# Batches 1 to 3 of a fused decoder layer: heads projected two ahead, the next group's first two in this group's last slots

### What does this kernel compute?

```python
def _attention(h, wq, bq, wk, bk, wv, bv, wo, bo):      # 16 heads of 128
    q = (h @ wq + bq); k = (h @ wk + bk); v = (h @ wv + bv)     # split into heads
    q = q * cos + _rotate_half(q) * sin
    k = k * cos + _rotate_half(k) * sin
    scores = jnp.einsum('bhqd,bhkd->bhqk', q, k) / math.sqrt(HD)
    scores = jnp.where(causal[None, None], scores, jnp.finfo(jnp.float32).min)
    probs = jax.nn.softmax(scores, axis=-1)
    out = jnp.einsum('bhqk,bhkd->bhqd', probs, v)
    return out @ wo + bo

x = _layernorm(x + rwkv_attention(x))                # time mixing with a scan over tokens
x = _layernorm(x + graph_mixing(ctx_512, x))         # keeps the top 153 of 512 similarities of each row
x = _layernorm(x + ffn(x))                           # ffn: a = _attention(layernorm(x)), then a mixture of 4 experts
```

### Which lines change?

In batches 1 to 3 head n + 2 is projected in the slot of head n, so slots 2 and 3 project heads 0 and 1 of the next group; a group begins with three of its four value tiles instead of two heads. A quarter of such a projection comes behind the transposes. The values are weighed one slot later, behind the next head's scores. In groups 0 to 2 the output projection moves behind the last slot; in group 3, where no head is left to project, it fills slots 2 and 3. The weights of q and k of a group are loaded in eight DMAs, one for each head and matrix, instead of two. On VectorE the key's cosines of head n + 1 stand between the maxima and the normalising of head n, and one round of the search stands in each slot there, slot 3 too, where the reciprocal of the scan (inverse) already was. Rounds and halvings in a batch are as many as before. One copy on ScalarE takes the place of two for the second bank of transposes, in all batches.

```diff
-    return ("start", "weighed0", "weighed1", "weighed2", "weighed3", "out")
+    return ("values0", "values1", "slot1", "slot2", "out0", "out1")
...
         return 1, (1, 1, 1, 0), (1, 1, 1, 2), 1
-    if g == 0:
-        return 0, (1, 1, 1, 0), (0, 1, 0, 1), 0
-    return 1, (1, 1, 1, 0), (1, 1, 1, 1), 1
+    return (0 if g == 0 else 3), (1, 1, 1, 1), (0, 0, 0, 1 if g == 0 else 2), 0
...
-        PT = [PrPT[:, P * o:P * (o + TC - j)] for j, o in enumerate((10, 14, 17, 19))]
+        PT = [PrPT[:, P * o:P * (o + TC - j)] for j, o in enumerate((10, 14, 18, 17))]
+        PT13 = PrPT[:, P * 14:P * 18]
...
+            def load_heads(b, g, heads):
+                for hh in heads:
+                    cols = slice(hh * P, (hh + 1) * P)
+                    for a in range(2):
+                        sp.wait_ge(s_QK, 8 * (NG * b + g - 1) + 8 + 2 * hh + a + 1)
+                        sp.dma_start(w2[:, a, :, :, cols].bitcast(F32), w_d[g, 1 + a][:, :, :, cols]).then_inc(s_wqk_head[hh], 16)
                 for g in range(1, NG):
+                    if b > 0:
+                        load_heads(b, g, (0, 1))
                     load_set(b, g, 0)
                     if b > 0 and g == 1:
                         store_out(b - 1)
-                    for i in range(1, 3):
-                        load_set(b, g, i)
+                    if b > 0:
+                        load_heads(b, g, (2, 3))
+                    else:
+                        for i in range(1, 3):
+                            load_set(b, g, i)
                     if more:
...
-                nc.scalar.copy(PT[1], ps[:, SB, 0:3 * P])
-                nc.scalar.copy(PT[3], ps[:, SB, 3 * P:T]).then_inc(s_PT, 1)
+                nc.scalar.copy(PT13, ps[:, SB, :]).then_inc(s_PT, 1)
                 act.wait_ge(s_T, 3 * n + 3)
                 nc.scalar.copy(PT[2], ps[:, SC, 0:2 * P]).then_inc(s_PT, 1)
...
+            def slots_of_group(b, g, more):
+                G = b * NG + g
+                at = counts(b, g)
+                def values_out(t):
+                    act.wait_ge(s_V, 4 * G + 4 + t + 1)
+                    nc.scalar.copy(Vg[:, t, :], ps[:, PJ + t, :]).then_inc(s_Ve, 1)
+                if g == 0:
+                    for hh in range(2):
+                        swapped(G, g, hh, 0)
+                        swapped(G, g, hh, 1)
+                values_out(0)
+                if "values0" in at:
+                    count(b + 1)
+                values_out(1)
+                if more:
+                    exponentials(4 * b + 4 + g)
+                if "values1" in at:
+                    count(b + 1)
+                values_out(2)
+                for hh in range(GH):
+                    m, n = 4 * g + hh, 4 * G + hh
+                    G2, g2, h2 = (G, g, hh + 2) if hh < 2 else (G + 1, g + 1, hh - 2)
+                    exps(n)
+                    if hh == 0:
+                        values_out(3)
+                    else:
+                        ot_out(n - 1, g, hh - 1)
+                    if f"slot{hh}" in at:
+                        count(b + 1)
+                    if m + 2 < HEADS:
+                        swapped(G2, g2, h2, 0)
+                    pt_out(n)
+                    if m + 2 < HEADS:
+                        swapped(G2, g2, h2, 1)
+                if "out0" in at:
+                    count(b + 1)
+                ot_out(4 * G + 3, g, 3)
+                if "out1" in at:
+                    count(b + 1)
...
+            def slots_of_group(b, g, more):
+                G, k = b * NG + g, b + 1
+                START, BEFORE, AFTER, _ = rounds(b, g)
+                at = counts(b, g)
+                if g == 0:
+                    rotate(G, g, 0, 0)
+                    rotate(G, g, 0, 1)
+                    moments(h)
+                if more:
+                    exponents(4 * k + g)
+                if g == 0:
+                    rotate(G, g, 1, 0)
+                    rotate(G, g, 1, 1)
+                for i in range(2):
+                    search(k, START - START // 2 if i == 0 else START // 2)
+                    if f"values{i}" in at:
+                        decide(k)
+                for hh in range(GH):
+                    m, n = 4 * g + hh, 4 * G + hh
+                    G1, g1, h1 = (G, g, hh + 1) if hh < 3 else (G + 1, g + 1, 0)
+                    G2, g2, h2 = (G, g, hh + 2) if hh < 2 else (G + 1, g + 1, hh - 2)
+                    keys = hh > 0 and m + 1 < HEADS
+                    maxima(n)
+                    if keys:
+                        if h1 >= 2:
+                            half_swapped(G1, g1, h1)
+                        cosines(G1, g1, h1, 1)
+                    search(k, BEFORE[hh])
+                    if more and hh == 3:
+                        inverse(4 * k + g)
+                    normalise(n)
+                    if keys:
+                        rotated(G1, h1, 1)
+                    if m + 2 < HEADS:
+                        rotate(G2, g2, h2, 0)
+                    if f"slot{hh}" in at:
+                        decide(k)
+                    if g == 0 and hh == 0:
+                        normed_to(("out", b - 1), h, fo).then_inc(s_fin, 1)
+                    if more and hh == 0:
+                        sums(4 * k + g)
+                    if more and hh == 3:
+                        gated(4 * k + g)
+                    if g == 0 and hh == 2:
+                        with_bias()
+                if g < NG - 1:
+                    rotate(G + 1, g + 1, 1, 1)
+                for i in range(2):
+                    if f"out{i}" in at:
+                        decide(k)
+                    search(k, AFTER[3] - AFTER[3] // 2 if i == 0 else AFTER[3] // 2)
+                for t in range(TC):
+                    dve.wait_ge(s_O, 4 * G + t + 5)
+                    v.tensor_tensor(h[:, t, :], ps[:, PJ + t, :], h[:, t, :], ALU.add).then_inc(s_Oe, 1)
...
+            def project_head(b, g, hh, a, ks=range(C)):
+                G = b * NG + g
+                n = 4 * G + hh
+                cols = slice(hh * P, (hh + 1) * P)
+                bank = PJ + 2 * (hh % 2) + a
+                if 0 in ks:
+                    if hh >= 2:
+                        pe.wait_ge(s_Ve, 4 * G + 2 * (hh - 2) + a + 1)
+                    elif g > 0:
+                        pe.wait_ge(s_rope, 2 * (n - 2) + 2 + a + 1)
+                    else:
+                        pe.wait_ge(s_Oe, 4 * G + 2 * hh + a + 1)
+                    if g > 0:
+                        pe.wait_ge(s_wqk_head[hh], 32 * ((b - 1) * (NG - 1) + g))
+                    elif hh == 0:
+                        ready(b, g, 1 + a)
+                for k in ks:
+                    if g == hh == a == 0:
+                        pe.wait_ge(s_xs, 8 * b + k + 1)
+                    ins = product(ps[:, bank, :], [(wh[:, a, k, cols], wl[:, a, k, cols], xh[:, k, :], xl[:, k, :])],
+                                  first=k == 0, last=k == C - 1)
+                if C - 1 in ks:
+                    ins.then_inc(s_QK, 1)
+            def scores(n, hh, behind=False):
                 pe.wait_ge(s_rope, 2 * n + 4)
                 q, k = qk[:, hh % 2, 0, :], qk[:, hh % 2, 1, :]
                 for t, dst in enumerate([ps[:, SA, 0:P], ps[:, SA, P:3 * P], ps[:, SB, 0:3 * P], ps[:, SC, 0:4 * P]]):
+                    if behind and t != 1:
+                        pe.wait_ge(s_PT, 3 * (n - 1) + max(t, 1))
                     mm(dst, q[:, t * P:(t + 1) * P], k[:, 0:(t + 1) * P], start=True, stop=False,
                        skip_group_check=True)
                     mm(dst[:, t * P:(t + 1) * P], identr[:, :], causal[:, :], start=False, stop=True,
                        skip_group_check=True).then_inc(s_S, 1)
 
-            def values(b, g):
+            def values(b, g, tiles=range(TC)):
                 G = b * NG + g
                 ready(b, g, 0)
-                for t in range(TC):
-                    pe.wait_ge(s_rope, 8 * G + t + 3)
+                for t in tiles:
+                    if b > 0 and g > 0:
+                        pe.wait_ge(s_Oe, 4 * G + t + 1)
+                    else:
+                        pe.wait_ge(s_rope, 8 * G + t + 3)
                     rows = slice(t * P, (t + 1) * P)
                     product(ps[:, PJ + t, :], [(xh[:, k, rows], xl[:, k, rows], wh[:, 2, k, :], wl[:, 2, k, :])
                                                for k in range(C)]).then_inc(s_V, 1)
@@ -1504,6 +1672,68 @@
                     rows = slice(t * P, (t + 1) * P)
                     product(ps[:, PJ + t, :], [(oh[:, hh, rows], ol[:, hh, rows], wh[:, 3, hh, :],
                                                 wl[:, 3, hh, :]) for hh in heads], first=heads[0] == 0, last=False)
+            def slots_of_group(b, g):
+                G = b * NG + g
+                if g == 0:
+                    for hh in range(2):
+                        project_head(b, g, hh, 0)
```

(104 more changed lines are left out.)

### What did one profiled run look like?

How to read it: one execution, slowest core, us unless ns; L and a number is a source line. 1 busy time by engine, 2 the same in 40 slices (tenths; PEclk the granted TensorE clock), 3 DMA queues, 4 the chain that set the end, 5 groups by cost and what they waited for, 6 DMA issues and landing times.

```text
span 1915.5 us, 22124 instructions
## 1 busy us (share of the span) xinstructions
PE 1783.2 (93%) x7392; PEld 1281.7 (67%) x7392; DVE 1331.5 (70%) x2654; ACT 979.0 (51%) x2022; POOL 690.2 (36%) x468
## 2 busy tenths in 40 slices
PE   8987988898989899999999999999999999999798
PEld 3433466676756676777767876777767877777576
DVE  6998887878776669878776598877865353434422
ACT  5656365666654446656643455655642344444222
POOL 3667333535463423323322223423412222222122
PEclk9998999999999899999999999999999999999999
DMA  7767544154374644233254533323344442332341
GB/s 293 280 216 278 203 155 174 72 182 170 111 297 152 238 163 163 97 148 141 96 220 154 214 111 148 132 105 148 131 167 148 171 154 89 132 132 88 132 145 53
DMA packets 38417, 306.69 MB, mean 160 GB/s; under 512 B 4624, under 2 KB 5008, under 8 KB 20640
## 3 DMA queue, kind: packets, MB, share of 16 engines
q1 hardware_dynamic: 35712, 286.36, 39.9%
q10 hardware_dynamic: 2592, 18.93, 2.8%
HBM read 230.82 MB, written 74.45 MB: 159 GB/s over the span
## 4 chain that ended last, share of the span: by engine, by line
PE 60%; DVE 17%; ACT 7%; DVEq 7%; POOL 5%; issue 3%; DMA 1%; ACTq 0%; POOLq 0%; SPq 0%
PE ps L1421 12%; PE ps L1423 12%; PE ps L1422 12%; PE ps L1466 7%; PE ps L1498 5%; POOL sh L556 2%; DVEq L112 2%; PE ps L1413 2%; PE ps L1402 2%; DVE qk L980 2%; DVE m L109 2%; PE ps L1564 2%; DVE PrPT L1004 2%; DVE wkv L1094 1%; DVEq L110 1%
## 5 line engine op out<-in xcount | busy, mean ns | idle before, releaser
L1421 PE MATMUL ps<-xh,w 128*128 128x512 f32 x768 | 304.7, 397 | 6.0 <-ACT rc L888 2.7
L556 POOL TENSOR_TENSOR sh<-sh,rope 128x512 f32<-128x512 f32 x128 | 185.6, 1451 | 324.2 <-ACT sh L774 271.3
L1423 PE MATMUL ps<-xh,w 128*128 128x512 f32 x768 | 300.2, 391 | 0.0
L1422 PE MATMUL ps<-xl,w 128*128 128x512 f32 x768 | 300.0, 391 | 0.0
L783 ACT ACTIVATE PrPT<-ps,nmax 128x128 f32<-128x128 f32 (+3 forms) x256 | 132.5, 526 | 134.2 <-DVE nmax L996 133.3
L735 ACT ACTIVATE signs<-tk,cand,sgn 128x512 bf16<-128x512 f32 x186 | 150.6, 816 | 81.0 <-DVE cand L1035 62.3
L1421 PE MATMUL ps<-w,oh 128*128 128x512 f32 x448 | 181.5, 405 | 6.1 <-POOL ol L577 3.7
L1498 PE MATMUL ps<-PrPT,Vg 128*128 128x512 f32 (+3 forms) x512 | 159.6, 456 | 27.2 <-ACT PrPT L787 24.1
L1466 PE MATMUL ps<-qk 128*128 128x128 f32 (+3 forms) x512 | 172.4, 457 | 13.4 <-DVE qk L980 13.4
L572 POOL TENSOR_TENSOR ol<-of,oh 128x512 fp32r<-128x512 f32 x64 | 83.0, 1296 | 274.7 <-ACT oh L799 274.7
L1421 PEld LDWEIGHTS ps<-xh,w 128*128 128x128 f32 x768 | 144.5, 188 | 50.6 <-issue 9.9
(11 more groups left out here) (198 smaller groups left out, 3666.9 us busy)
## 6 DMA issues: line engine op xcount, KB each, us to landing
w<-w_scratch SPq DMA_DIRECT2D x78, 2048.0 KB, 8.0
w_scratch<-w SPq DMA_DIRECT2D x18, 2048.0 KB, 10.4
ws<-in_wset SPq DMA_DIRECT2D x36, 512.0 KB, 5.8
kvr_scratch<-h SPq DMA_DIRECT2D x48, 256.0 KB, 5.7
w_scratch<-w ACTq DMA_DIRECT2D x6, 2048.0 KB, 12.2
wkv<-kvr_scratch SPq DMA_DIRECT2D x16, 768.0 KB, 4.5
qk<-in_wset ACTq DMA_DIRECT2D x10, 512.0 KB, 6.1
sim_scratch<-simst SPq DMA_DIRECT2D x4, 1024.0 KB, 9.2
```

What stands on the lines that cost most here:

```text
L556: tt(sh[:, a, :], sh[:, a, :], rope[:, 1, :], ALU.mult).then_inc(s_rs, 1)
L1421: mm(dst, ah, bh, start=start, stop=False, skip_group_check=True)
L1422: mm(dst, ah, bl, start=False, stop=False, skip_group_check=True)
L1423: ins = mm(dst, al, bh, start=False, stop=stop, skip_group_check=True)
```

### How long did it take before?

| | us |
|---|---|
| time, median of 3 (lowest to highest) | 1919.38 (1912.27 to 1921.51) |
| the profiled execution | 1917.31 |
| its span in the trace | 1915.5 |
| TensorE busy | 1783.2 (93%) |
| VectorE busy | 1331.5 (70%) |
| ScalarE busy | 979.0 (51%) |
| GpSimd busy | 690.2 (36%) |
| granted TensorE clock, mean | 0.983 |
| one matmul of a projection, start to start (128x512), in the timeline | 0.227 |
| scores of a head, start to start of what follows | 2.55 |
| values weighed of a head, the same | 2.23 |

### What was predicted before the run?

TensorE was taken as the bound, with little left to win. 31 us of waits removed, 26 us given back and about 4 us of understated waits gone made net about 9 us: 1910 us, range 1892 to 1934.

### Did it help?

Slower: a run takes 0.64% more time than it did.

The kernel after the change takes 1929.43 us (median of 4, 1927.9 to 1932.54) against 1919.33 before: a ratio of 1.0064, 95% interval 1.0043 to 1.0084, so slower by 0.6%. The profiled execution took 1932.54 us, its span is 1930.7 us.

What follows compares the result with a forecast made beforehand.

Steps and rivals of the forecast that it cites:

- The old waits vanish: In attention, TensorE's waits for rotated heads, copied transposes and most for normalised probabilities go: 31 us over three batches.
- VectorE gives it back in slot 3: Slot 3, batches 1 and 2: TensorE waits for VectorE, 2.6 us a group (15.6 in six), 4.8 in two last groups.
- The other waits: At group starts, exponents and two search rounds ahead of the first maxima cost about 1 us in six groups.
- A wait was priced at its own length: TensorE's new waits, in slot 3 and at group starts, were charged 26 us, with no clock loss added.
- Waits that idle time understates: A few TensorE waits that the trace's idle times understate go too, saving about 4 us.
- The strongest rival of the prediction: VectorE falls behind in every slot, 2 us more at eight groups' starts and slot 2 (32 us): 1942; slower, chance 0.22.

### Why was the prediction wrong?

The prediction said 1910 us, with a chance of 0.45 for faster by over 0.5% and 0.22 for slower. The kernel takes 1929.4 us, 0.6% slower. What of it stood, and what failed:

- **The old waits vanish (right in kind, a little too large).** It took 31 us of TensorE's waits off: 13 in each of batches 1 and 2, 5 in batch 3. The waits of the scores for rotated heads and of the weighing for copied transposes are gone from the attention of all three. With those for normalised probabilities the trace before has 10.6, 12.0 and 3.7 us of them, 26 in all.
- **VectorE gives it back in slot 3 (right).** It worked out 8.9 us of VectorE between scores and transposes against 6.3 of cover, a wait of 2.6 us. The trace shows 2.77 us in the second and third group, and 2.3 in the last, where 2.4 was said. With the 3.35 us reciprocal moved behind the normalising and the rotations these waits went, and the kernel took 1905.9 us instead of 1929.4.
- **The other waits (the step that failed first).** It charged 1 us at each group start, 6 us in all, which the trace does not show (0.2 us). It left out three others, in each of batches 1 and 2. The first is 3.4 us of the value projection in the first group, which now comes ahead of the first scores and needs head 1 rotated, while VectorE still does moments (3.1 us) and exponents (6 us) before that rotation. The second is in that group's slots: 1.6 us in slot 1, and 1.1 us more in slot 3. The third is 2.7 us of the output projection in the last group's slot 2, which writes where head 3's key still lies until it is rotated, and VectorE rotates that key only behind the maxima, a search round and the normalising. The waits for probabilities (13.1 us a batch) and for rotated heads (6.1) come to 19 us, 38 in both batches, instead of the 26 us charged. Moving just the moments behind the rotation, with the reciprocal already moved, took another 11.3 us off, to 1894.6.
- **A wait was priced at its own length (the step that failed next).** After eight of the twelve waits above 2 us TensorE's matmuls ran at the lower clock level, half pace, for a while: the eight stretches last 34 us in the clock's record. Two groups with the same 2.8 us wait differ by 1.4 us, 72.8 against 71.4, by this alone; behind the wait of 3.4 us it was 1.5. Taken so, the half clock costs some 14 us in the two batches, and by the run with the reciprocal moved, half a us for each, 17: an estimate from these cases. Before, the waits there were many and below 1.5 us, and no half clock followed them.
- **Waits that idle time understates (too small).** It took 4 us for them. The stretches show 13 to 16 us saved in the three batches that idle time does not count, as the rest of the sum below. Most of it is where the weighing no longer stands behind the transposes: 0.25 us a head beside the recorded idle time, 12 us in 48 heads, an estimate from the timelines. This miss went the other way and hid a part of the two above, by luck.

So the main cause is VectorE's order, not the work: the change turned 44 recorded waits below 1.5 us in batches 1 and 2 (22.6 us) into twelve of 2.3 to 3.8 us and two of 1.6 (38.4 us). TensorE's idle time there grew by 14 us (51.5 against 37.4), and the half clock came on top. The sum with the measured terms, over the stretches of the three batches: 12.2 us more idle time, 14 to 17 of half clock, and 13 to 16 saved beside idle time, an estimate as the rest of the measured 13.2. Apart from the two misplaced steps of VectorE the change is a gain: with both moved it runs in 1894.6 us, 1.2% faster than before (ratio 0.9884, 0.9863 to 0.9904).

That long waits are the cause of the half clock, and not a companion, was tried the other way round: the kernel before, with two search rounds moved ahead of the normalising in slot 3 and the same work, had eight waits of 2.4 to 3.9 us, 19.3 us more idle time, half clock behind four of them, 17 us of half clock where it had none, and took 1944.6 us, 27.7 more. The loads by head are not the cause: put alone into the kernel before they left it at 1916.4 us against 1916.9.

The strongest rival of the prediction, VectorE falling behind in every slot for 1942 us, had the side right and the mechanism wrong: in slots 1 and 2 of the middle groups no wait of over 0.2 us shows, and the waits stand only where a long VectorE step, or several in a row, lie ahead of what TensorE asks for.

Open stays why the half clock follows one wait and not its twin 73 us later (the wait of 2.77 us that begins at 841.6 us with it, that of 2.76 us at 914.4 without). The Trainium skill ("TensorE: Matmul & The Clock Gate", Part 1) says that the two levels are 1.2 and 2.4 GHz and that the gate goes by how busy the engine has been lately, so that the same kernel can meet it in different phases. The 0.425 us between matmuls of 512 columns agree with the lower level, and 0.227 lies 6% above what 2.4 GHz would give, 0.213 (an estimate from the page's figure); no run here tells the phase.

### What carries over to other kernels?

When work is moved ahead on the bounding engine, walk through the other engine's program order once for each kind of group, first, middle and last, and put a number on each consumer's new cover: here the middle groups were priced, and of the first and the last only slot 3. Keep long steps with no waiting consumer (a 3.35 us reciprocal, 3 us of moments) behind the short ones that TensorE asks for; the two moves gave 35 us. On a TensorE that is 93 to 95% busy, as here, count a wait of 2 us or more as its length and another 1.3 to 1.7 us for each 3.4 us at half pace that may follow, as it did behind 8 of 12 such waits here, and prefer several short waits to one long one.

### What did the runs show of the hardware?

The trace's record of the clock and the spacing of the matmuls tell the same. The matmuls of the value projection above ran at half pace from 717.6 to 721.0 us, and the granted clock from 717.7 to 721.1 us is 0.50; from 728.9 to 732.3, where they start 0.227 us apart again, it is 1.00. The transposes behind the wait that ends at 844.4 us are slow, and the record's stretch begins at 844.0; in the kernel with the waits put in it is 840.7 and 840.6. In the attention of batches 1 and 2 every half-clock stretch after the change begins between 1.8 us before and 1.1 us after the end of a wait above 2 us. So which wait brought a stretch can be read from the granted clock of a short window just behind it. The same page of the Trainium skill, in "Seeing it yourself", warns not to trust the single events of this record fully without a cross-check; here the spacing of the matmuls bears them out.

72,000 more packets of 512 bytes, at 41% DMA share instead of 36% in the attention of batch 1, cost nothing that can be measured: 1916.4 against 1916.9 us.
